# Selective scans on one core: which of two operands has two buffers, and which lies in PSUM

## The diff under test

dA gets two buffers in SBUF, in the place that dB had; dB gets one buffer in PSUM, in the place that dA had. The waits follow: the exponential of step n waits for scan n-2 instead of scan n-1, and the product of step n waits for scan n-1 instead of scan n-2. du stays in PSUM. Memory used is the same, and no instruction is added or taken away but in the waits.

```diff
-        dB = part(late, 6 * L, [2, L])
+        dA = part(late, 6 * L, [2, L])
...
-        dA, du, _, Y = (q[:, :, :].rearrange("p a b -> p (a b)") for q in Q)
+        dB, du, _, Y = (q[:, :, :].rearrange("p a b -> p (a b)") for q in Q)
...
                     ac.wait_ge(dt_ok, b * KI + m + 1)
-                    if n:
-                        ac.wait_ge(h_ok, n)
-                    A(dA[:, :], dt[:, (b * KI + m) % 2, :], ACT.Exp, scale=acol[:, m, i % NS:i % NS + 1]).then_inc(dA_ok, 1)
+                    if n >= 2:
+                        ac.wait_ge(h_ok, n - 1)
+                    A(dA[:, n % 2, :], dt[:, (b * KI + m) % 2, :], ACT.Exp, scale=acol[:, m, i % NS:i % NS + 1]).then_inc(dA_ok, 1)
...
                     dv.wait_ge(du_ok, t + 1)
-                    if n >= 2:
-                        dv.wait_ge(h_ok, n - 1)
-                    v_.tensor_tensor(dB[:, n % 2, :], du[:, :], bb[:, n % NBB, :], ALU.mult).then_inc(dB_ok, 1)
+                    if n:
+                        dv.wait_ge(h_ok, n)
+                    v_.tensor_tensor(dB[:, :], du[:, :], bb[:, n % NBB, :], ALU.mult).then_inc(dB_ok, 1)
...
-                    v_.tensor_tensor_scan(h[:, n % NH, :], dA[:, :], dB[:, n % 2, :], 0.0, ALU.mult, ALU.add).then_inc(h_ok, 1)
+                    v_.tensor_tensor_scan(h[:, n % NH, :], dA[:, n % 2, :], dB[:, :], 0.0, ALU.mult, ALU.add).then_inc(h_ok, 1)
```

## The program it belongs to

```python
# B = 4 sequences of length L = 1024, D_INNER = 512 channels, D_STATE = 16 states
A = -jnp.exp(A_log)
def step(h, inp):
    dt_t, B_t, C_t, u_t = inp
    dA = jnp.exp(dt_t[:, :, None] * A)
    h = h * dA + (dt_t * u_t)[:, :, None] * B_t[:, None, :]
    y = jnp.einsum('bcs,bs->bc', h, C_t)
    return (h, y)
_, ys = jax.lax.scan(step, h0, xs)
y = jnp.swapaxes(ys, 0, 1) + u * D_skip
y = y * silu(z)
```

## Where the time went without the edit

| | us |
|---|---|
| median of 3 runs | 2273.08 |
| lowest and highest | 2271.77, 2279.57 |
| the profiled execution, its own time | 2278.36 |
| its span in the profile | 2276.6 |
| VectorE busy (75%) | 1701.8 |
| TensorE busy (85%) | 1932.1 |
| ScalarE busy (55%) | 1255.5 |
| GpSimd busy (54%) | 1225.3 |
| first scan starts, last scan starts | 950.6, 1899.4 |

### One profiled run, no edit

How to read it: one execution, slowest core, us unless ns; L and a number is a source line. 1 busy time by engine, 2 the same in 40 slices (tenths; PEclk the granted TensorE clock), 3 DMA queues, 4 the chain that set the end, 5 groups by cost and what they waited for, 6 DMA issues and landing times. The chain is left out here.

```text
span 2276.6 us, 25470 instructions
## 1 busy us (share of the span) xinstructions
PE 1932.1 (85%) x7940; PEld 1055.5 (46%) x7956; DVE 1701.8 (75%) x2324; ACT 1255.5 (55%) x1646; POOL 1225.3 (54%) x651
## 2 busy tenths in 40 slices
PE   5699889978996998889879998999876677998994
PEld 3335544643463364333325332433332235887884
DVE  4984688378737924699999989998989995333887
ACT  3873585278427822667654666466644344664663
POOL 2701541071118010388788899989986774222665
PEclk8899899999998999999999999899989989999997
DMA  6510551074016303688888889988899994223442
GB/s 181 126 38 0 148 130 19 1 188 108 1 41 163 75 38 71 138 298 291 282 288 304 291 271 289 306 305 274 264 287 375 336 329 147 98 98 103 144 143 86
DMA packets 177318, 402.62 MB, mean 177 GB/s; under 512 B 48174, under 2 KB 77104, under 8 KB 176034
## 3 DMA queue, kind: packets, MB, share of 16 engines
q1 hardware_dynamic: 165154, 371.09, 52.5%
q0 software_dynamic: 12032, 29.90, 4.5%
HBM read 356.30 MB, written 45.51 MB: 176 GB/s over the span
## 5 line engine op out<-in xcount | busy, mean ns | idle before, releaser
L1225 POOL TENSOR_TENSOR late<-late,rows 128x1024 f32<-128x1024 f32 x256 | 603.3, 2365 | 152.0 <-DVE late L1702 147.8
L1875 PE MATMUL m_Q<-late,ident_m 128*128 128x512 f32 x1024 | 528.0, 647 | 150.0 <-POOL late L1225 112.9
L1702 DVE TENSOR_TENSOR_SCAN late<-m_Q,late 128x1024 f32<-128x1024 f32 x256 | 586.3, 2290 | 51.2 <-ACT m_Q L1411 23.1
L1411 ACT ACTIVATE m_Q<-late,acol 128x1024 f32<-128x1024 f32 x256 | 286.1, 1117 | 361.6 <-DVE late L1702 360.1
L1875 PEld LDWEIGHTS m_Q<-late,ident_m 128*128 128x128 f32 x1024 | 194.1, 201 | 447.5 <-POOL late L1225 243.8
L1695 DVE TENSOR_TENSOR late<-m_Q,rows 128x1024 f32<-128x1024 f32 x256 | 306.9, 1199 | 11.9 <-DMA rows<-bc_s 11.8
L489 DVE SCALAR_TENSOR_TENSOR early<-early,work 128x1024 f32<-128x1024 f32 x128 | 155.9, 1218 | 32.9 <-ACT early L625 30.5
L1934 PE MATMUL m_Q<-late 128*128 128x128 f32 x1248 | 158.6, 281 | 8.8 <-issue 0.9
L1934 PEld LDWEIGHTS m_Q<-late 128*128 128x128 f32 x1248 | 146.8, 193 | 36.1 <-issue 34.7
L313 POOL TENSOR_TENSOR qkh<-early,qkh 128x1024 bf16<-128x1024 f32 x12 | 25.5, 2129 | 252.2 <-ACT qkh L593 252.2
L633 ACT ACTIVATE early<-early 128x1024 f32<-128x1024 f32 x128 | 134.9, 1054 | 42.5 <-DVE early L494 41.2
(11 more groups left out here) (234 smaller groups left out, 3382.0 us busy)
## 6 DMA issues: line engine op xcount, KB each, us to landing
rows<-bc_s SPq DMA_DIRECT2D x512, 512.0 KB, 5.6
rows<-st_s SPq DMA_DIRECT2D x64, 384.0 KB, 5.7
st_s<-qkh SPq DMA_DIRECT2D x16, 768.0 KB, 6.1
r_s<-late SPq DMA_DIRECT2D x39, 256.0 KB, 2.0
rows<-st_s SPq DMA_DIRECT2D x64, 128.0 KB, 6.4
xin<-in_x SPq DMA_DIRECT2D x4, 1024.0 KB, 8.9
xres<-in_x SPq DMA_DIRECT2D x4, 1024.0 KB, 5.4
mx_s<-s SPq DMA_DIRECT2D x4, 1024.0 KB, 4.5
```

Source lines behind the costliest of these rows:

```text
L1225: nc.gpsimd.tensor_tensor(pr[:, n % NH, :], h[:, n % NH, :], cb[:, n % NCB, :], ALU.mult).then_inc(pr_ok, 1)
L1411: A(dA[:, :], dt[:, (b * KI + m) % 2, :], ACT.Exp, scale=acol[:, m, i % NS:i % NS + 1]).then_inc(dA_ok, 1)
L1702: v_.tensor_tensor_scan(h[:, n % NH, :], dA[:, :], dB[:, n % 2, :], 0.0, ALU.mult, ALU.add).then_inc(h_ok, 1)
L1875: ins = mm(half(Y, c), ident[:, :], half(pr[:, n % NH, :], c), start=False, stop=(n % NS == NS - 1), skip_group_check=True)
```

## A guess before measuring

VectorE was taken to bound the scan part. Adding 54 to 59 us for the product's wait, taking off 23.1 for waits on ScalarE and adding 3 of gap gave + 34 to 39 us on 2273: 2309 us, range 2294 to 2322.

## Timing with the edit

Run time went up by 1.6%.

The kernel became slower. Its median went from 2272.42 us (8 runs, 2268.16 to 2279.57) to 2310.03 us (8 runs, 2308.53 to 2313.25): a ratio of 1.0165, 95% interval 1.0151 to 1.0179.

A forecast was written before the change was run, and what follows sets the result against it.

The forecast's parts named there:

- its sum: Scan part: + 54 to 59 us for the product's wait, - 23.1 for waits on ScalarE, + 3 of gap: + 34 to 39.
- VectorE sets the pace of the scan part: Scan part: VectorE's scan (2290 ns) and product (1199 ns) bound each step; ScalarE, idle 361.6 us before exponentials, has room.
- The product's wait: Between scan and next product on VectorE: waiting for scan n costs 0.21 to 0.23 us a step, 54 to 59 us.
- Places in PSUM or SBUF leave the durations as they are: Scan part: each operation keeps one input in PSUM and one in SBUF, so moving tensors leaves durations unchanged.
- The 24 waits on ScalarE: Before 24 of 256 scans: VectorE's 23.1 us of waiting for exponentials goes, as ScalarE can run one step ahead.
- + 3 us of gap that stays in those 24 places: Before the 24 scans that waited for ScalarE: a gap of 0.12 us each still remains, + 3 us.
- The rival: Product behind scan: VectorE passes on its own finished work without a gap, only 23.1 us go, about 2252 us; faster: 0.07.
- 28.1 us over 232 scans: Idle time before scans that ScalarE did not end, 0.12 us each, taken as nearly the same gap as VectorE's own wait.

## Looking back

### Why the prediction was right in its sum, and where steps of it missed

The measured outcome is + 37.6 us (2272.42 to 2310.03), and its cause is one wait. With one buffer for the product, the product of the next step waits on VectorE for the scan just issued on the same engine. With that wait put into the kernel before, alone, all buffers and places as they were, the kernel took 2308.20 us against 2270.18 on the same chip (ratio 1.0169, where the whole change has 1.0165). In the other direction, in a version of the changed kernel that kept half of dt u and of the sum to free a PSUM buffer, a second product buffer without the wait brought the time from 2308.52 to 2267.15 us.

- **VectorE sets the pace of the scan part, ScalarE with 361.6 us of idle time has room, and nothing hides what is added on VectorE.** Right for the changed kernel, wrong for the kernel before. There the exponential had one buffer, so it waited for the scan and the next scan waited for it: the scan takes 2.29 us, the exponential starts 0.10 us behind it and takes 1.12, and the next scan starts 0.03 us behind that, 3.54 us in all, which is the whole step (3.53 to 3.54 us). In its trace 231 of 255 scans started within 0.05 us of the exponential's end; in the changed kernel 16 did. ScalarE's idle time was spent waiting for the scan (360.1 of the 361.6 us) and was no room. The step grew from 3.53 to 3.74 us, nearly all of the wait's price, only because VectorE's own work was close behind: where neither a wait for the exponential nor one for the scan held it, in the version with a second product buffer and exponentials that ran ahead, a step took 3.50 us.
- **The product's wait costs the overlap of 0.09 us and a gap of 0.12 to 0.14, 0.21 to 0.23 us a step, 54 to 59 in all.** Right in size. The start of a scan to the start of the product behind it went from 2.20 to 2.42 us, with the product to scan distance nearly the same (1.34 and 1.33): 0.21 us a step, 53.6 us over 255 steps. That the gap was sized right is partly luck, as told below.
- **Places in PSUM or SBUF leave the durations as they are, as each operation keeps one input in each.** Right in effect: the scans take 2290 and 2285 ns, the exponentials 1117 and 1143, which the longer step hides, and of the product's extra 34 ns 26 (1225 against 1199 ns) come with the wait alone too. That condition mattered more than the prediction knew: in a kernel whose odd scans had both inputs in SBUF, these scans took 3696 ns, and the kernel 2441.64 us.
- **The 24 waits on ScalarE, 23.1 us, go because ScalarE can run a step ahead.** This step failed in its mechanism. The waits fell to 7.0 us, and the second buffer of the exponentials did not do it. With the wait on the product alone and one exponential buffer they fell to 7.6 us; in the changed kernel, with the exponential made to wait for the scan before it again, they stayed at 6.9 us and the kernel took 2311.51 us, within the noise of 2310.03. The slower step gives them back, in two ways. First, with the wait alone an exponential ended 0.24 us ahead of its scan instead of 0.03, so 0.2 us of any delay was hidden. Second, the delays shrank: 27 exponentials started more than 0.02 us later behind their scan than is usual before, by 21.9 us in all, and 22 by 11.7 us with the wait alone. The two largest delays fell from 2.6 to 0.8 and 0.7 us, and in both ScalarE had sat for a result of TensorE that now came sooner after the scans. That this holds for all of them is argued, and no run takes it apart.
- **+ 3 us of gap that stays in those 24 places, and the rows of B left out of the sum.** Not small beside the error of the sum: the waits on rows of B gave back 5.5 us in the profiles (11.8 to 6.3), which the sum had at nothing. By luck that stood in for what the waits on ScalarE did not give: 16.1 + 5.5 = 21.6 us came off, where the prediction took 23.1 - 3 = 20.1. In the profiles the sum is then 53.6 - 21.6 = 32.0 us, against 31.5 measured there; the medians lie 37.6 us apart, as the profiled execution of before was 6 us above its median.
- **The rival, that a wait on VectorE's own finished work costs nothing, so about 2252 us.** Wrong: with that wait put into the kernel before, alone, it took 2308.20 us.

The gap of 0.12 to 0.14 us was read from the distance between a product and the scan behind it, and taken for the price of a wait of VectorE on itself. Most of those scans started 0.03 us behind an exponential and not because their product had ended. The prediction also took the idle time for which the profile names no releaser, 28.1 us over 232 scans, as VectorE's own; but of the 255 scans ScalarE was the last to finish before 247, and the profile names it only for the 24 long waits. VectorE's own gap from product to scan was 0.09 us in every kernel whose exponentials were done earlier, and without the product's wait product to scan was then 1.29 us instead of 1.34. The gap that the new wait added is another one, from scan to product, and measured 0.13 us (2.42 - 2.29). So the number was right though it was read from a wait on ScalarE. In the product to scan distance two changes cancelled: the gap shrank by 0.04 us, and the product's record grew by 34 ns.

The Trainium skill, VectorE: DVE Perf Modes, section "The DRAIN you can't avoid", reports a chain of eight copies that took the same time with a semaphore after each and with one after the last alone, so that the semaphore cost nothing extra there. Carried over to a scan and a product, that would have brought the time near the 2252 us of the rival. It does not carry over: with a wait for the scan in front, the product starts 2.42 us after the scan's start, without one 2.20.

### What to carry to other kernels

When two consecutive instructions of one engine use the same tensor, look at what a second buffer buys them even though they run in order: here it let the product start 0.22 us sooner behind each scan, and beside a product that waits, the second buffer of the exponentials bought nothing that shows (2310.03 us with it, 2311.51 with its wait put back). An engine's idle time is not room when it waits for the very engine that waits for it: add up the ring of the two, here 2.29 + 0.10 + 1.12 + 0.03 us, and compare it with the step. And an idle time for which a profile names nobody can still be a short wait for another engine: compare the ends of both inputs with the start. Where a step repeats hundreds of times, read start-to-start distances in the timeline rather than idle columns, since an overlap of 0.09 us is in none of them. Waits that another engine causes in a slower stage may vanish for the slowness alone, so credit them to a buffer only after putting its wait back. Where scans like these run beside a busy GpSimd, keep one of the two inputs in PSUM.

### What the runs showed of the hardware

- A scan of 128 x 1024 f32 with both inputs in SBUF took 3696 ns on average beside a busy GpSimd, up to 8147, and 2290 at least; with one input in PSUM 2272 to 2292 over all kernels here. The long ones ended 2.14 to 2.16 us after a GpSimd instruction had ended, the longest after three in a row. GpSimd's own products slowed as well, from 2365 to 2538 ns on average. Half of the scans placed so cost some 170 us (2441.64 against 2270.18).
- A wait of VectorE for the instruction right in front of it cost 0.22 us between scan and product (2.42 against 2.20 us start to start), in both placements.
- The hand-over from the end of one record to the start of the next took 0.09 us from product to scan and 0.13 from scan to product, both on VectorE; 0.10 us from scan to exponential and 0.03 from exponential to scan, between VectorE and ScalarE.
- A product's record was 26 ns longer with the wait than without it, in SBUF (1225 against 1199 ns) and in PSUM (1233 against 1207).
